# The opening of a routed feed-forward kernel: fewer constant products, column sums ahead of transposes, and the router's product between them

### What does this kernel compute?

```python
x = x + 0.5 * _L0_ffn_ref(_layernorm(x), gate_w, w1, b1, w2, b2)

# in _L0_ffn_ref, for one batch entry
seq_rep = hidden_states.mean(axis=1)              # mean over its tokens
router_logits = seq_rep @ gate_w                  # 8 experts
probs = softmax(router_logits)
top_w, top_i = top_k(probs, 2)
top_w = top_w / top_w.sum()
for e in range(E):                                # only the chosen two count
    hmid = gelu(hidden_states @ w1[e] + b1[e])
    y = hmid @ w2[e] + b2[e]
    out = out + combine[:, e] * y
```

### What was edited?

Of the products of the constant tile, ten stand ahead of the sums instead of thirteen, and the two between the sums and the router's product are gone. The first four tiles are summed and transposed in alternation as before. The last four are summed first; then two of them are transposed, the router's product follows, and then the other two are transposed. On VectorE the maxima and the index stand ahead of the first half of z_lo.

```diff
-    WARM_EARLY, WARM_SUM, WARM = 13, 2, 6
+    WARM_EARLY, WARM = 10, 6
...
-            for t in range(NT):
+            def sum_first(t):
                 pe.wait_ge(f_norm_done, t + 1)
                 last = nc.tensor.matmul(y_ps[:, 0:P // 2], f_tok[:, t, :], ones[:, 0:P // 2],
                                         start=t == 0, stop=t == NT - 1)
                 if t == NT - 1:
                     last.then_inc(zsum_up, 1)
-                last = nc.tensor.transpose(aux_ps[:, t * P:(t + 1) * P], f_tok[:, t, :], ident[:, :])
-                if t % (NT // 2) == NT // 2 - 1:
-                    last.then_inc(f_turned_head if t < NT // 2 else f_turned, 1)
-            for _ in range(WARM_SUM):
-                nc.tensor.matmul(hid_ps[:, 0, 0:P], ones[:, :], ones[:, :], start=True, stop=True)
+
+            def turn_tiles(tiles, done):
+                for t in tiles:
+                    last = nc.tensor.transpose(aux_ps[:, t * P:(t + 1) * P], f_tok[:, t, :], ident[:, :])
+                if done:
+                    last.then_inc(done, 1)
+
+            for t in range(NT // 2):
+                sum_first(t)
+                turn_tiles((t,), f_turned_head if t == NT // 2 - 1 else None)
+            for t in range(NT // 2, NT):
+                sum_first(t)
+            turn_tiles(range(NT // 2, NT // 2 + 2), None)
             pe.wait_ge(small_in, 16)
             pe.wait_ge(zsum_ready, 1)
             nc.tensor.matmul(y_ps[:, HALF:HALF + E], zsum[:, 0:1].broadcast_to([P, P]), gate_sb[:, :],
                              start=True, stop=True).then_inc(logits_up, 1)
-
+            turn_tiles(range(NT // 2 + 2, NT), f_turned)
             for _ in range(WARM):
                 nc.tensor.matmul(hid_ps[:, 0, 0:P], ones[:, :], ones[:, :], start=True, stop=True)
...
             pass_normalise(0)
+            route(0)
             split_z_first(0)
-            route(0)
             split_z_first(1)
```

### What did one profiled run look like?

How to read it: one execution, slowest core, us unless ns; L and a number is a source line. 1 busy time by engine, 2 the same in 40 slices (tenths; PEclk the granted TensorE clock), 3 DMA queues, 4 the chain that set the end, 5 groups by cost and what they waited for, 6 DMA issues and landing times.

```text
span 258.3 us, 4609 instructions
## 1 busy us (share of the span) xinstructions
PE 251.7 (97%) x1540; PEld 218.6 (85%) x1540; DVE 211.1 (82%) x536; ACT 195.1 (76%) x236; POOL 82.9 (32%) x90
## 2 busy tenths in 40 slices
PE   7999999999999999999999999999999999999994
PEld 7979999998998979899979999878678687887894
DVE  4656587798589799999999999999999998675712
ACT  1255664866999877968848989999989957979650
POOL 5225306920019700995502957500306002000000
PEclk9999999999999999999999999999999999999998
DMA  6589749855100077430700700700007000570022
GB/s 194 176 255 338 121 81 362 177 221 206 63 0 0 13 94 242 47 38 9 260 0 0 81 4 0 247 0 0 0 4 246 0 0 3 155 229 24 0 84 82
DMA packets 21975, 26.18 MB, mean 101 GB/s; under 512 B 1280, under 2 KB 17152, under 8 KB 21952
## 3 DMA queue, kind: packets, MB, share of 16 engines
q1 hardware_dynamic: 15312, 22.39, 26.6%
q0 software_dynamic: 5280, 2.88, 9.3%
q10 hardware_dynamic: 1360, 0.62, 0.9%
HBM read 16.98 MB, written 6.29 MB: 90 GB/s over the span
## 4 chain that ended last, share of the span: by engine, by line
PE 91%; ACT 3%; issue 2%; DMA 1%; DVE 1%; POOL 0%; SPq 0%; DVEq 0%; ACTq 0%; POOLq 0%
PE hid_ps L845 32%; PE y_ps L873 28%; PE y_ps L898 10%; PE aux_ps L984 5%; PE aux_ps L940 4%; PE aux_ps L1016 3%; PE aux_ps L1005 3%; PE hid_ps L1023 2%; PE y_ps L917 1%; PE aux_ps L965 1%; ACT hid L639 1%; DMA m_tok<-wpack_dram 1%; ACT late L729 1%; PE y_ps L1028 1%; PE hid_ps L917 1%
## 5 line engine op out<-in xcount | busy, mean ns | idle before, releaser
L845 PE MATMUL hid_ps<-z_hi,w_parts 128*128 128x512 f32 x256 | 83.9, 410 | 0.4 <-ACT w_parts L592 0.4
L873 PEld LDWEIGHTS y_ps<-w_sb,hid 128*128 128x128 f32 x640 | 77.1, 192 | 4.3 <-DMA w_sb<-wpack_dram 0.8
L873 PE MATMUL y_ps<-w_sb,hid 128*128 128x128 f32 x640 | 78.1, 275 | 0.4 <-ACT hid L639 0.4
L639 ACT ACTIVATE hid<-hid_ps,w_sb 128x1024 f32<-128x1024 f32 x56 | 61.8, 1109 | 16.7 <-PE hid_ps L845 16.4
L845 PEld LDWEIGHTS hid_ps<-z_hi,w_parts 128*128 128x128 f32 x256 | 45.2, 189 | 9.5 <-issue 1.4
L845 PE MATMUL hid_ps<-z_lo,w_parts 128*128 128x512 f32 x128 | 40.1, 394 | 0.0
L1223 DVE TENSOR_TENSOR hid_lo<-hid,hid_hi 128x1024 fp32r<-128x1024 f32 x19 | 22.9, 1218 | 7.8 <-ACT hid_hi L646 7.8
L845 PEld LDWEIGHTS hid_ps<-z_lo,w_parts 128*128 128x128 f32 x128 | 24.0, 188 | 5.6
L646 ACT ACTIVATE hid_hi<-hid 128x1024 fp32r<-128x1024 f32 x19 | 19.6, 1054 | 1.3 <-PE y_ps L898 1.2
L486 POOL TENSOR_SCALAR bias_tok<-w_sb,coef 128x128 f32<-128x128 f32 x10 | 7.3, 734 | 39.1 <-DMA w_sb<-wpack_dram 25.2
L1110 DVE TENSOR_SCALAR f_tok<-xt,f_mv,f_rstd 128x128 f32<-128x128 f32 x64 | 17.7, 351 | 2.0 <-POOL f_rstd L464 1.9
(11 more groups left out here) (149 smaller groups left out, 465.4 us busy)
## 6 DMA issues: line engine op xcount, KB each, us to landing
w_parts<-w_split SPq DMA_DIRECT2D x12, 512.0 KB, 4.1
w_split<-mix_tmp SPq DMA_DIRECT2D x8, 512.0 KB, 4.9
w_sb<-wpack_dram SPq DMA_DIRECT2D x9, 322.5 KB, 4.0
xt<-bias_tok POOLq DMA_DIRECT2D x5, 512.0 KB, 6.5
late<-wpack_dram SPq DMA_DIRECT2D x2, 1024.0 KB, 7.1
w_sb<-wpack_dram SPq DMA_DIRECT2D x6, 258.5 KB, 4.3
xt<-x_dram SPq DMA_DIRECT2D x3, 512.0 KB, 8.4
out_dram<-xt SPq DMA_DIRECT2D x3, 512.0 KB, 3.2
```

The source lines that it names most:

```text
L639: nc.scalar.activation(hid[:, slot % HBUF, :], hid_ps[:, slot % 2, :], ACT.Gelu, bias=bias).then_inc(hid_ready, 1)
L845: last = nc.tensor.matmul(hid_ps[:, slot % 2, cols], w, z[:, q % 2, cols], start=first, stop=end)
L873: last = nc.tensor.matmul(y_ps[:, cols], hid[:, slot % HBUF, cols], w_sb[:, q % 2, k, W2_AT + f * P:W2_AT + (f + 1) * P], start=t == 0 and ...
```

### How fast was the old version?

| what | value |
|---|---|
| median of three runs | 259.51 us |
| profiled execution, its own time | 260.13 us |
| profiled execution, span | 258.3 us |
| TensorE matmul busy | 251.7 us (97%) |
| VectorE busy | 211.1 us (82%) |
| ScalarE busy | 195.1 us (76%) |
| granted TensorE clock in every stretch up to 30 us | 1.00 |
| TensorE waiting for ScalarE's first split weights, ended by line 592 | 0.4 us, once |

### What was predicted before the run?

TensorE was taken to bound the kernel, busy 251.7 of 258.3 us, with the opening a chain through four engines. The split starting 0.8 to 1.2 us earlier gave 259.5 - 1.0 = 258.5 us, range 257.9 to 259.6.

### What happened to the run time?

Change in run time: -0.22%.

The changed kernel took 259.0 us, the median of 12 runs (258.7 to 259.43), beside 259.49 us for the kernel before (12 runs, 259.11 to 260.29). The ratio is 0.9978 with a 95% interval of 0.9969 to 0.9988: faster by 0.22%, some 0.5 us. (A ratio is estimated from the runs and is not the quotient of the two medians; in this document the two differ by up to about 0.1%.)

The account below looks back on a forecast made before the run.

Parts of the forecast that it names:

- The path: Opening: a chain through four engines releases the first real product; TensorE is dense afterwards, so nearly all gained reaches the end.
- The new times of the opening: Opening: copy of the sum at 8.9, router's product at 9.2, 1.1 us earlier; split 0.8 to 1.2 us earlier.
- the second half of z_hi might hold ScalarE up: Opening, near the index: the second half of z_hi may hold ScalarE for 0.1 to 0.3 us.
- the first term: Start of the opening: three warm products fewer are worth 3 x 5.91/13 = 1.36 us, ending near 6.3 instead of 7.64.
- the 0.2% to which I had given 0.70: Whole kernel: faster by over 0.2%, chance 0.70; within 0.2% 0.17, slower by over 0.2% 0.13.
- The order of sums and transposes: Opening: last four sums free of transposes, so the last sum ends near 8.7 against 9.92; no separate gain given.
- The way to slower: Opening: less early work leaves TensorE slow longer; first real product about 1 us later, 260.5 us; slower by over 0.2%: 0.13.

### Why was the prediction right in its mechanism and too large in its size?

The main cause of the measured outcome is the three constant products fewer, and their gain is there only in executions in which the thirteen ended late. TensorE runs the first of them at 0.227 us per instruction and later ones at little more than half of that; where the pace changes differs from one execution to the next. Thirteen products ended at 7.64 and 6.69 us in two traces of the kernel before, and at 6.29 in one of the new order with thirteen kept. The first tile is normalised at 6.3 to 6.8. So the products delayed the column sums by about 1 us in the first trace of the kernel before, and not at all in the other two. Ten products instead of thirteen, with nothing else changed, took 259.27 us against 259.56 of before (ratio 0.9986, interval 0.9975 to 0.9997); the new order with thirteen products kept took 259.59 (ratio 1.0007, interval 0.9991 to 1.0022).

The single runs show the same. Of the 57 runs of the kernel before, 27 took more than 259.6 us, up to 260.29; of the 42 runs with ten products, in either order, none did; of the 12 with the new order and thirteen products, 6 did. Ten products in the old order took away the long runs and left the shortest as they were (259.03 us before, 259.01 with ten); with the whole change the shortest took 258.70.

Point by point:

- **The path.** I said that the opening is a chain from the tiles over the column sum, the router's product and the index to ScalarE's split of the first weights, and that TensorE is dense behind it. This held: in eight traces, of both kernels and of the four variants run, the time minus the start of the first real product is 247.68 to 247.86 us.
- **The new times of the opening.** I put the copy of the sum at 8.9, the router's product at 9.2 and the split 0.8 to 1.2 us earlier; the changed kernel's trace has 8.86, 9.18 and 1.10 us earlier (10.97 against 12.07). The copy did not stand behind the first half of z_hi, which was out at 8.54, but waited 0.33 us for the last sum. That the second half of z_hi might hold ScalarE up did not happen: it ran from 9.85 to 10.45, and the split started 0.95 us after the index (0.94 before).
- **The step that failed in size** is the first term, "3 x 5.91/13 = 1.36 us", taken off the median of 259.5. That term fits the first traces of the two kernels, in which the products end 1.33 us apart (6.31 against 7.64). But the row it came from belongs to an execution of 260.13 us, 0.6 above the median, in which all 26 instructions of the thirteen products ran at the slow pace. With the offset of 247.7 to 247.9, a time of 259.5 has its first real product at 11.6 to 11.8 us (an estimate from the eight traces), not at 12.44: the full microsecond is there to be taken in some executions, and little or nothing in the others. Forecast were 1.0 us; the medians showed 0.5, or 0.22% with an interval of 0.12 to 0.31%, so it was partly luck that the gain still came out above the 0.2% to which I had given 0.70.
- **The order of sums and transposes** I counted inside the same microsecond. Its own part is small: from the start of the normalisation to the first real product it takes 5.30 us where the old order takes 5.43, in traces in which the tiles set the pace. Of these 0.13 us, 0.12 are gained ahead of the copy of the sum. By the medians alone it is not settled: 259.15 with the order beside 259.32 with the five products fewer alone, with overlapping intervals. What it does where the products end late stays open; with thirteen products some of its executions took 260.1 us and one 261.28, and none of those was traced.
- **The maxima ahead of z_lo** bring nothing here, as the trace is read: VectorE sat idle for 1.24 us ahead of the maxima, the first half of z_hi was there at 8.54, and one half of z_lo takes 0.68 us, so it would have fitted in front. In the old order with ten products, where that half does stand in front, VectorE still waited 0.43 us for the router's product before the maxima. The place of the maxima was not run alone.
- **The two products behind the sums** cost next to nothing: with ten products ahead of the sums, with these two and without them alike, the old order takes 5.43 us from the tiles to the first real product.
- **The way to slower**, less early work that keeps TensorE at the slow pace, did not come: the changed kernel's sums, transposes and later constant products ran at the quick pace in both of its traces, and its 12 runs end at 259.43.

### What carries over to other kernels?

Before a row's duration is taken off a median, compare the profiled execution's own time with that median; where it lies above, some row in it is longer than usual, and it may be the very one the forecast is built on. Filler on an engine that changes its pace has no fixed price: size it so that it ends ahead of the work that stands behind it even in the slowest execution (ten products, none at the quick pace, ended at 6.31 us here, and the first sum still waited 0.20 us for its tile; fewer than ten were not run), and count as gain only what sticks out behind that work. When two events race for the same start, here the last constant product and the first tile, a saving on one of them is worth the difference to the other and not its own length.

### What did the runs show of the hardware?

The pace of TensorE changes by nearly a factor of two inside one row of equal products, and the granted clock does not show it. The busy time by stretch of the changed kernel (stretch; its length; busy time and instructions of TensorE, weight loads, VectorE, ScalarE, GpSimd; granted clock; DMA share, GB/s):

```profile
1.70:6.20 4.50, 4.47 (x20) 4.34 (x20) 2.71 (x19) 1.28 (x1) 2.21 (x7) 1.00 0.85 214
9.70:11.30 1.60, 1.45 (x13) 1.26 (x12) 1.55 (x6) 0.93 (x3) 0.00 (x0) 1.00 0.44 141
```

Twenty instructions of the constant product fill 4.47 us in the first stretch, and twelve of the same shape take 1.50 us by the timeline, nearly all of it in the second, 0.22 against 0.125 us each, at a granted clock of 1.00 in both. By the Trainium skill, page "TensorE: Matmul & The Clock Gate", section "What you observe", bf16 products in a row start with a slow gap and go over to one about half as long, at a point that differs from run to run by about 0.5 us either way. The traces agree on the two paces, with records of 421 ns that turn into records of 274 ns, and show a wider spread. With ten products ahead of the sums and nothing else changed, a record of 274 ns stands in a row whose last instruction starts at 5.4 us; in the first trace of the kernel before, the last of 26 instructions starts at 7.2 us and none took less than 421 ns:

```profile
L1023 PE MATMUL hid_ps<-ones x20: 274/421/579, 1.7 to 5.4; 128*128 128x128 f32 x20
```

The figures in ns are the shortest, median and longest record, those behind them the first and last start in us. Thirteen products ended at 6.29, 6.69 and 7.64 us.

The arrival of the input is the second source of scatter. The normalisation of the tiles started between 5.93 and 6.45 us in eight traces; in the latest of them VectorE had waited 0.49 us for x.
